# Biases as whole rows turned on TensorE, raw weights a step later, 32 blocks without a loop, in a two-layer kernel

## The chip, the cores and the metric

The kernel runs on one core of a Trainium2 chip. The core has TensorE (PE; PEld is its weight load), VectorE (DVE), ScalarE (ACT), GpSimd (POOL) and SyncE (SP), which here only issues loads and stores. The time is device microseconds (us) of one execution; lower is better.

## The reference, cut to what matters

The input is 8 batches of 1024 tokens of 256 numbers. Layer 0 adds a state-space scan and a mixture of experts (MoE) with 8 experts, two for each token; layer 1 adds an attention whose softmax runs over an axis of length one, so that it comes to a sum over tokens, and a second MoE. The change lies around that second MoE:

```
logits = xt @ wg; topv, topi = top_k(softmax(logits), 2)
disp[topi, pos] += xt                    # 8 experts, at most 2048 rows each, in order
h = relu(disp @ w1 + b1)                 # w1: 8 x 256 x 1024, b1: 8 x 1024
y = h @ w2 + b2                          # w2: 8 x 1024 x 256
out = sum_k gate_k * y[topi_k, pos_k]
```

All of it is float32. Of a product's two operands each is split into a high and a low part, and three products of the parts are added.

## The kernel before, in words

The five engines each run a program of their own, and semaphores order them; every order is written out by hand.

**The end of layer 0** (from line 455 on SP) goes through 16 half batches of 512 tokens. For half batch n SP loads two things one or two steps ahead: the turned rows (`turned_in(n)`, line 455, into `xT4`, whose two buffers the profile names `xT` and `pair`) and the rows of the two experts of each token (`yl`, line 494, two buffers). It issues them when VectorE has read the buffer (`yl_read`) and TensorE has used the other (`gu4_ps`). VectorE adds the experts' rows (`end_experts`, line 1845, once for each of the two), sums (`end_sum`, L1856), takes the statistics of the layer norm, chooses the two experts of the next MoE (`end_choose`) and finds their places (`end_slots`). TensorE does the products and turns; `end_logits` makes the logits in bank 7, ScalarE copies them (`end_lt`), `end_lx` turns them (L1337), ScalarE copies again (`end_lg`, L941). In iteration n it is the logits of n - 1. GpSimd computes the norm's power (`pows`, L628) and sends each token's row to its place in DRAM by an indirect store (`put1`, L643), at most ten for an iteration.

**The first expert's weights.** `w1_raw` and `w2_raw` lie where the first half of the normalized rows (`xn`) lay. They can be loaded only when these rows have been sent; GpSimd says so by `half_dispatched`. SP waits for it at n == 13, behind the loads of half batch 13, and then issues two loads of `w1_raw` (L499), one of `w2_raw` (L500) and that of the biases (L501). The biases are wanted as a column for each expert and each 128 hidden units: `b1c[128, 8, 8]`. The load takes them from DRAM in that order, so each number is a run of its own, 8192 of four bytes. All four count on `first_in`; ScalarE waits for 64 of it (four loads of 16) and makes the high parts of the weights (L968), VectorE the low parts (L1973).

**The 32 blocks.** Each expert has four blocks of 512 rows. For a block n, `up2` on TensorE (L1400) makes 8 column blocks j of 128 hidden units, six matmuls each, in two banks by turns; it waits for `hf`, by which ScalarE has emptied the bank. ScalarE's `hidden` (L991) adds the bias and takes the relu into `hf`, two buffers; it waits for `h_lo`, by which VectorE has emptied that buffer. VectorE's `hidden` makes the high and low parts (`hTh`, L2005; `hTl`, L2006). `down2` (L1413) makes 96 matmuls, and VectorE's `results` add them up (L2014, L2019). `low` and `high` prepare the rows of the next block. GpSimd loads and splits the next expert's weights, and gathers and stores the partial sums.

The loops over these blocks differ from engine to engine. TensorE has a loop of three trips over two experts (eight blocks each), and the last two experts are written out behind it. ScalarE has seven trips of one expert. VectorE has the first two experts written out, then a loop of two trips over two experts, then the last two written out.

Of the kernel before, what the change touches and what calls it, by code (L numbers as in the profile page):

```python
# [34 lines left out]
def bass_ssm_moe_then_attention_moe(  # L35
# [3 lines left out]
    f32, f32r, bf16 = mybir.dt.float32, mybir.dt.float32r, mybir.dt.bfloat16  # L39
    u32, i32 = mybir.dt.uint32, mybir.dt.int32  # L40
    ALU, ACT, AX = mybir.AluOpType, mybir.ActivationFunctionType, mybir.AxisListType
    ds = bass.ds

    P = 128
    NB, S, D = x_in.shape
# [5 lines left out]
    NG = D // CG  # L51
    DK = D // P
    E, _, I = wg_in.shape
    H = w1_in.shape[2]
    HK = H // P
# [26 lines left out]
    with ctx:  # L82
        def sb(name, shape, dt=f32, c=ctx):
            return c.enter_context(nc.sbuf_tensor(name, shape, dt))

        def pb(name, shape, dt=f32, c=ctx):
            return c.enter_context(nc.psum_tensor(name, shape, dt))
# [5 lines left out]
        def sem(name):  # L93
            if name not in sems:
                sems[name] = ctx.enter_context(nc.semaphore(name))
            return sems[name]


        ident = sb("ident", [P, P])
# [124 lines left out]


        cE = ExitStack()
        sb("wdgap", [P, NB, D], f32, cE)
        pair = sb("pair", [P, 2, DK, 4 * P], f32, cE)
        gT4 = pair[:, 1, :, :]
        sl4 = sb("sl4", [P, 4 * P], f32, cE)  # L230
# [59 lines left out]
        b1c = sb("b1c", [P, E, HK], f32, cF)  # L290
# [6 lines left out]
        bank = [pb(f"bank{i}", [P, 512]) for i in range(8)]  # L297
# [86 lines left out]
        def _(sp):  # L384
# [4 lines left out]
            with nc.allow_non_contiguous_dma(reason="small"):  # L389
# [64 lines left out]
                def turned_in(n):  # L454
                    sp.dma_start(xT4[n % 2][:, :, :, :].rearrange("p (h a) k m -> p h (a k m)", h=2),  # L455
                                 xts[2 * n:2 * n + 2].rearrange("h p a k m -> p h (a k m)")).then_inc(sem(f"turned{n % 2}"), 16)
# [22 lines left out]
                sp.wait_ge(sem("rows_stored"), 2)  # L479
                sp.wait_ge(sem("consts1"), 1)  # L480
                sp.dma_start(wg1[:, :, 0:E], wgate_in.rearrange("(k p) e -> p k e", p=P)).then_inc(sem("wg1_in"), 16)

                def store(b):

                    sp.wait_ge(sem("att_add"), b + 1)
                    sp.dma_start(o_v[b], yb[:, b * TB:(b + 1) * TB, :]).then_inc(sem("residual_out" if b else "batch0_out"), 16)

                for n in range(2 * NB):
                    if n >= 2:

                        sp.wait_ge(sem("yl_read"), n - 1)
                        sp.wait_ge(sem("gu4_ps"), n - 1)
                        turned_in(n)
                    sp.dma_start(yl[:, n % 2, :, :, :], y_h[n]).then_inc(sem(f"yl_in{n % 2}"), 16)
                    if n == 13:

                        sp.wait_ge(sem("half_dispatched"), 1)
                        for k in range(DK):
                            sp.dma_start(w1_raw[:, k, :], w1_v[0, k]).then_inc(sem("first_in"), 16)  # L499
                        sp.dma_start(w2_raw[:, :, :], w2_v[0]).then_inc(sem("first_in"), 16)  # L500
                        sp.dma_start(b1c[:, :, :], b1_in.rearrange("e (k p) -> p e k", p=P)).then_inc(sem("first_in"), 16)  # L501
                for b in range(NB // 2):
                    store(b)

# [246 lines left out]
        def _(act):  # L751
# [186 lines left out]

            def end_lg(n):
                act.wait_ge(sem("lx1_ps"), n + 1)  # L940
                nc.scalar.activation(lg1[:, 4 * n:4 * n + 4, :], bank[7][:, 3 * P:4 * P].rearrange("p (t e) -> p t e", t=4)[:, :, 0:E],  # L941
                                     ACT.Copy).then_inc(sem("lg1"), 1)

# [17 lines left out]
            for j in range(2):  # L961
                end_nT(2 * NB - 1, j)
            end_lt(2 * NB - 1)
            end_lg(2 * NB - 1)

            for hi, raw, k in ((w1h0, w1_raw, 1), (w2h0, w2_raw, 2)):
                act.wait_ge(sem("first_in"), 64)
                nc.scalar.activation(hi[:, :, :], raw[:, :, :], ACT.Copy).then_inc(sem("w_high"), 1)  # L968

            act.sem_inc(sem("hf"), 2)  # L970
            act.wait_ge(sem("first_in"), 64)
            nc.scalar.activation(warm[:, :], part[:, :], ACT.Sigmoid)

            def high(n):
# [38 lines left out]
        def _(pe):  # L1013
# [320 lines left out]

            def end_lx(n):
                pe.wait_ge(sem("lt1"), n + 1)
                nc.tensor.transpose(bank[7][:, 3 * P:4 * P], lt1[:, :], ident[:, :]).then_inc(sem("lx1_ps"), 1)  # L1337

            def end_ranks(u):
# [39 lines left out]
            n = 2 * NB - 1  # L1379
# [3 lines left out]
            end_rows(n, 1)  # L1383
            end_logits(n)
            end_lx(n)
            end_att(2, NB - 1)
            end_ranks(NU - 1)
# [3 lines left out]
            def up2(e, n, r):  # L1391
                pe.wait_ge(sem("w_split"), e * 4 + 2)
                pe.wait_ge(sem("fTl"), n * 2 + 2)
                for j in range(HK):
                    pe.wait_ge(sem("hf"), n * HK + (j + 1))
                    o, w = bank[2 + j % 2], j * P
                    first = True
                    for k in range(DK):
                        for wt, xx in ((w1h, fTh), (w1l, fTh), (w1h, fTl)):
                            last = nc.tensor.matmul(o[:, :], wt[r][:, k, w:w + P], xx[:, k, :], start=first, stop=(k == DK - 1 and xx is fTl))  # L1400
                            first = False
                    last.then_inc(sem("h_ps"), 1)

            def down2(e, n, r, par):
                pe.wait_ge(sem("w_split"), e * 4 + 4)
                pe.wait_ge(sem("fy_free"), n + 1)
                for j in range(HK):
                    pe.wait_ge(sem("h_lo"), n * HK + (j + 3))
                    for a in range(4):
                        o = bank[4 + 2 * par + a // 2][:, (a % 2) * D:(a % 2 + 1) * D]  # L1410
                        hh, hl = hTh[:, j, a * P:(a + 1) * P], hTl[:, j, a * P:(a + 1) * P]
                        for i, (x, y) in enumerate(((hh, w2h), (hh, w2l), (hl, w2h))):
                            last = nc.tensor.matmul(o, x, y[r][:, j, :], start=(j == 0 and i == 0 and a % 2 == 0),  # L1413
                                                    stop=(j == HK - 1 and i == 2), skip_group_check=True)
                last.then_inc(sem("f_ps"), 1)

            def block2(e, eh2, r, jb, last=False):
                n = e * 4 + jb
                up2(e, n, r)
                down2(e, n, r, jb % 2)  # L1420

            pe.wait_ge(sem("att_add"), NB)
            with pe.Fori(0, E // 2 - 1) as t:
                for r in range(2):
                    for jb in range(4):
                        block2(t * 2 + r, None, r, jb)
            for r in range(2):
                for jb in range(4):
                    block2(E - 2 + r, None, r, jb, r == 1 and jb == 3)

        @block.vector
        def _(dve):
# [641 lines left out]
```

## Time and profile before

| what | us |
|---|---|
| median of three timed runs | 1570.58 (1567.73 to 1576.33) |
| profiled execution, and its span | 1579.96, 1578.3 |
| TensorE busy in the span | 1447.4 (92%) |
| VectorE, GpSimd, ScalarE busy | 1061.9, 847.2, 634.6 |
| from the first to the last product of the 32 blocks | 826.7 to 1564.5 |
| a block: up, down | 11.19, 11.5 |

The timed runs and the profiled execution are different executions, so durations of the trace are to be held against the profiled one. Of the profile's views, the chain of waits follows the span back from its last instruction, each piece being what released the next one; the table of waits adds up who stood for whom; a timeline gives the instructions of an engine in order, runs of like ones merged, and in brackets how long the engine stood before and for what. L12 is line 12 of the kernel; SPq is an issue of a load by SP; "issue" is time in which an engine waited for nothing that the profile shows.

### The profile page before, as it was taken

The page shows a single profiled execution, that of the slowest core. Times are in us where ns is not written, and L with a number is a line of the kernel's source. Part 1 is how long each engine was busy: PE and PEld are TensorE (multiplying, and loading weights), DVE is VectorE, ACT ScalarE, POOL GpSimd, SP SyncE. Part 2 cuts the span into 40 slices and gives each one's busy share as a digit, 9 for nine tenths or more (in the row PEclk, how much of TensorE's full clock was granted, in tenths as well). Part 3 has the DMA queues.
Part 4 walks back from the last instruction along what each step waited for, and adds up shares of the span by engine and source line. Part 5 has one row for each costly group of instructions (what it writes and reads, how often), then busy time and mean ns, then how long its engine had stood idle before and what let it go on. Part 6 is the DMA issues. An engine that isn't in the chain of part 4 may idle for free.

```text
span 1578.3 us, 34672 instructions
## 1 busy us (share of the span) xinstructions
PE 1447.4 (92%) x11141; PEld 1232.7 (78%) x11143; DVE 1061.9 (67%) x2605; ACT 634.6 (40%) x1441; POOL 847.2 (54%) x789
## 2 busy tenths in 40 slices
PE   6788899999999989996739999999999999999996
PEld 6687888777777766664528899899888889989995
DVE  5664112267777757885886777869787796977773
ACT  4855013356666656774423223222322232332231
POOL 2127776366666624775643645546464545646442
PEclk8999669999999999998869999999999999999998
DMA  7624659855556455667276534352352435345311
GB/s 204 227 85 128 193 169 282 234 189 183 183 172 193 150 178 181 205 228 181 105 223 171 115 69 110 75 99 71 95 114 64 76 91 111 81 100 115 72 45 37
DMA packets 241895, 221.05 MB, mean 140 GB/s; under 512 B 119756, under 2 KB 199700, under 8 KB 241768
## 3 DMA queue, kind: packets, MB, share of 16 engines
q1 hardware_dynamic: 196488, 118.63, 30.4%
q0 software_dynamic: 41168, 100.43, 19.7%
q8 instruction: 84, 1.38, 0.4%
q10 hardware_dynamic: 4112, 0.26, 0.2%
q14 instruction: 43, 0.35, 0.1%
HBM read 133.14 MB, written 87.84 MB: 140 GB/s over the span
## 4 chain that ended last, share of the span: by engine, by line
PE 52%; DVE 6%; SPq 2%; issue 2%; DMA 1%; ACT 1%; POOL 1%; DVEq 0%; POOLq 0%; ACTq 0%
PE bank L1413 23%; PE bank L1400 23%; PE bank L1304 1%; PE bank L1309 1%; PE bank L1292 1%; SPq L501 1%; DVE xn L1845 1%; SPq L455 1%; DMA yl<-expert_rows 1%; PE bank L1318 1%; DVE yb L1871 1%; DVE yb L1856 1%; DVE est L1816 1%; PE bank L1354 1%; PE bank L1283 0%
## 5 line engine op out<-in xcount | busy, mean ns | idle before, releaser
L991 ACT ACTIVATE hf<-bank,b1c 128x512 f32<-128x512 f32 x256 | 176.3, 689 | 452.4 <-PE bank L1400 366.1
L1413 PE MATMUL bank<-w2h,hTl 128*128 128x256 f32 x1024 | 290.0, 283 | 0.0
L1413 PE MATMUL bank<-w2l,hTh 128*128 128x256 f32 x1024 | 290.0, 283 | 0.0
L1413 PE MATMUL bank<-w2h,hTh 128*128 128x256 f32 x1024 | 290.0, 283 | 0.0
L2006 DVE TENSOR_TENSOR hTl<-hf,hTh 128x512 fp32r<-128x512 f32 x256 | 239.0, 934 | 8.8
L1400 PE MATMUL bank<-fTh,w1h 128*128 128x512 f32 x512 | 206.8, 404 | 29.5 <-DVE fTl L1997 24.6
L698 POOL DMA_INDIRECT fp<-out_dram,idxu x128 | 144.0, 1125 | 165.1 <-issue 88.0
L706 POOL DMA_INDIRECT out_dram<-fp,idxu x128 | 130.6, 1020 | 189.4 <-DVEq L2022 158.0
L1400 PE MATMUL bank<-fTl,w1h 128*128 128x512 f32 x512 | 203.8, 398 | 0.0
L1400 PE MATMUL bank<-fTh,w1l 128*128 128x512 f32 x512 | 202.9, 396 | 0.0
L608 POOL DMA_INDIRECT expert_rows<-ey,eidx x136 | 143.7, 1057 | 109.5 <-DVE ey L1772 72.9
L1413 PEld LDWEIGHTS bank<-w2l,hTh 128*128 128x128 f32 x1024 | 196.6, 192 | 1.4
L1413 PEld LDWEIGHTS bank<-w2h,hTh 128*128 128x128 f32 x1024 | 196.6, 192 | 1.4
L1413 PEld LDWEIGHTS bank<-w2h,hTl 128*128 128x128 f32 x1024 | 196.6, 192 | 0.0
L2005 DVE CAST hTh<-hf 128x512 fp32r<-128x512 f32 x256 | 135.5, 529 | 66.2 <-ACT hf L991 63.7
L588 POOL DMA_INDIRECT dispatched<-xn,slot_u x128 | 126.2, 986 | 68.6 <-issue 43.5
L643 POOL DMA_INDIRECT dispatched<-xn,slot x128 | 125.7, 982 | 57.0 <-issue 35.5
L1218 PE MATMUL bank<-wgu,eT 128*128 x544 | 141.1, 382 | 0.4 <-DVE eh L1761 0.2
L1400 PEld LDWEIGHTS bank<-fTh,w1h 128*128 128x128 f32 x512 | 97.6, 191 | 51.5 <-issue 30.3
L1400 PEld LDWEIGHTS bank<-fTl,w1h 128*128 128x128 f32 x512 | 97.4, 190 | 25.1
L1218 PEld LDWEIGHTS bank<-wgu,eT 128*128 128x128 f32 x544 | 101.6, 190 | 18.4 <-issue 5.1
L1400 PEld LDWEIGHTS bank<-fTh,w1l 128*128 128x128 f32 x512 | 97.8, 191 | 22.0
(296 smaller groups left out, 2600.4 us busy)
## 6 DMA issues: line engine op xcount, KB each, us to landing
er<-dispatched SPq DMA_DIRECT2D x34, 518.0 KB, 5.6
th<-conv_kernels SPq DMA_DIRECT2D x32, 512.0 KB, 6.7
yl<-expert_rows SPq DMA_DIRECT2D x16, 1024.0 KB, 7.9
fq<-dispatched SPq DMA_DIRECT2D x128, 128.0 KB, 4.0
turned_rows<-xt SPq DMA_DIRECT2D x32, 256.0 KB, 2.6
xr<-in_L_attn_x_dram SPq DMA_DIRECT2D x16, 512.0 KB
out_dram<-yb SPq DMA_DIRECT2D x8, 1024.0 KB, 6.9
wr<-in_L_ffn_w_dram POOLq DMA_DIRECT2D x14, 512.0 KB, 7.3
```

The costliest lines, as they stand in the source:

```text
L455: sp.dma_start(xT4[n % 2][:, :, :, :].rearrange("p (h a) k m -> p h (a k m)", h=2), xts[2 * n:2 * n + 2].rearrange("h p a k m -> p h (a k ...
L588: nc.gpsimd.indirect_dma_start(disp, bass.IndirectOffsetOnAxis(ap=slot_u[:, i, k:k + 1], axis=0), xn[:, i, :], None).then_inc(sem("dispatc ...
L608: nc.gpsimd.indirect_dma_start(yexp, bass.IndirectOffsetOnAxis(ap=eidx[:, r, a, :], axis=0), ey[:, r, a, :], None).then_inc(sem(f"e_out{r} ...
L643: nc.gpsimd.indirect_dma_start(disp, bass.IndirectOffsetOnAxis(ap=slot1[:, i, k:k + 1], axis=0), xn[:, i, :], None).then_inc(sem(f"seconds ...
L698: nc.gpsimd.indirect_dma_start(fp[:, par, j, :], None, o_rows, bass.IndirectOffsetOnAxis(ap=idxu[:, par, j, :], axis=0), bounds_check=N - ...
L706: nc.gpsimd.indirect_dma_start(o_rows, bass.IndirectOffsetOnAxis(ap=idxu[:, par, j, :], axis=0), fp[:, par, j, :], None, bounds_check=N - ...
L991: nc.scalar.activation(hf[:, j % 2, :], bank[2 + j % 2][:, :], ACT.Relu, bias=b1c[:, ds(e, 1), j]).then_inc(sem("hf"), 1)
L1218: last = nc.tensor.matmul(bank[2 + r][:, 0:2 * I], eT[:, r, k, :], w.rearrange("p o i -> p (o i)"), start=(k == 0), stop=(k == DK - 1))
L1400: last = nc.tensor.matmul(o[:, :], wt[r][:, k, w:w + P], xx[:, k, :], start=first, stop=(k == DK - 1 and xx is fTl))
L1413: last = nc.tensor.matmul(o, x, y[r][:, j, :], start=(j == 0 and i == 0 and a % 2 == 0), stop=(j == HK - 1 and i == 2), skip_group_check=True)
L2005: u.run(v.tensor_copy(hTh[:, j, :], hf[:, j % 2, :]))
L2006: v.tensor_tensor(hTl[:, j, :], hf[:, j % 2, :], hTh[:, j, :], ALU.subtract).then_inc(sem("h_lo"), 1)
```

## The change

The load of the biases is replaced by one of 64 whole rows of 128 numbers into `b1r`, issued behind the gate weights `wg1`, ahead of the loop over half batches. `b1r` takes up a space that was a gap (`wdgap`). In `end_lx(8)` TensorE turns it into a free part of bank 7, and in `end_lg(8)` ScalarE copies it from there to `b1c`, ahead of its copy of the logits. The three loads of raw weights are issued at n == 14 instead of 13, and `first_in` counts three loads. TensorE's loop over the blocks is written out: all 32 blocks stand one behind the other. The loops of the other engines stay.

```diff
--- before.py
+++ after.py
@@ -224,7 +224,7 @@
 
 
         cE = ExitStack()
-        sb("wdgap", [P, NB, D], f32, cE)
+        b1r = sb("b1r", [P, NB, D], f32, cE)[0:E * HK, 0, 0:P]
         pair = sb("pair", [P, 2, DK, 4 * P], f32, cE)
         gT4 = pair[:, 1, :, :]
         sl4 = sb("sl4", [P, 4 * P], f32, cE)
@@ -479,6 +479,7 @@
                 sp.wait_ge(sem("rows_stored"), 2)
                 sp.wait_ge(sem("consts1"), 1)
                 sp.dma_start(wg1[:, :, 0:E], wgate_in.rearrange("(k p) e -> p k e", p=P)).then_inc(sem("wg1_in"), 16)
+                sp.dma_start(b1r, b1_in.rearrange("e (k p) -> (e k) p", p=P)).then_inc(sem("b1_in"), 16)
 
                 def store(b):
 
@@ -492,13 +493,12 @@
                         sp.wait_ge(sem("gu4_ps"), n - 1)
                         turned_in(n)
                     sp.dma_start(yl[:, n % 2, :, :, :], y_h[n]).then_inc(sem(f"yl_in{n % 2}"), 16)
-                    if n == 13:
+                    if n == 14:
 
                         sp.wait_ge(sem("half_dispatched"), 1)
                         for k in range(DK):
                             sp.dma_start(w1_raw[:, k, :], w1_v[0, k]).then_inc(sem("first_in"), 16)
                         sp.dma_start(w2_raw[:, :, :], w2_v[0]).then_inc(sem("first_in"), 16)
-                        sp.dma_start(b1c[:, :, :], b1_in.rearrange("e (k p) -> p e k", p=P)).then_inc(sem("first_in"), 16)
                 for b in range(NB // 2):
                     store(b)
 
@@ -938,6 +938,8 @@
 
             def end_lg(n):
                 act.wait_ge(sem("lx1_ps"), n + 1)
+                if n == 8:
+                    nc.scalar.activation(b1c[:, :, :].rearrange("p e k -> p (e k)"), bank[7][:, 2 * P:2 * P + E * HK], ACT.Copy).then_inc(sem("b1c"), 1)
                 nc.scalar.activation(lg1[:, 4 * n:4 * n + 4, :], bank[7][:, 3 * P:4 * P].rearrange("p (t e) -> p t e", t=4)[:, :, 0:E],
                                      ACT.Copy).then_inc(sem("lg1"), 1)
 
@@ -964,11 +966,12 @@
             end_lg(2 * NB - 1)
 
             for hi, raw, k in ((w1h0, w1_raw, 1), (w2h0, w2_raw, 2)):
-                act.wait_ge(sem("first_in"), 64)
+                act.wait_ge(sem("first_in"), 48)
                 nc.scalar.activation(hi[:, :, :], raw[:, :, :], ACT.Copy).then_inc(sem("w_high"), 1)
 
+            act.wait_ge(sem("b1c"), 1)
             act.sem_inc(sem("hf"), 2)
-            act.wait_ge(sem("first_in"), 64)
+            act.wait_ge(sem("first_in"), 48)
             nc.scalar.activation(warm[:, :], part[:, :], ACT.Sigmoid)
 
             def high(n):
@@ -1334,6 +1337,9 @@
 
             def end_lx(n):
                 pe.wait_ge(sem("lt1"), n + 1)
+                if n == 8:
+                    pe.wait_ge(sem("b1_in"), 16)
+                    nc.tensor.transpose(bank[7][:, 2 * P:2 * P + E * HK], b1r, ident[0:E * HK, 0:E * HK])
                 nc.tensor.transpose(bank[7][:, 3 * P:4 * P], lt1[:, :], ident[:, :]).then_inc(sem("lx1_ps"), 1)
 
             def end_ranks(u):
@@ -1420,13 +1426,9 @@
                 down2(e, n, r, jb % 2)
 
             pe.wait_ge(sem("att_add"), NB)
-            with pe.Fori(0, E // 2 - 1) as t:
-                for r in range(2):
-                    for jb in range(4):
-                        block2(t * 2 + r, None, r, jb)
-            for r in range(2):
+            for e in range(E):
                 for jb in range(4):
-                    block2(E - 2 + r, None, r, jb, r == 1 and jb == 3)
+                    block2(e, None, e % 2, jb, e == E - 1 and jb == 3)
 
         @block.vector
         def _(dve):
```

## Rows read from the trace of the kernel before

**Rows 1.** The chain of waits, 690 to 840 us: start, length, what.

```profile
714.20 16.84 SPq L501
...
731.15 12.28 SPq L455
743.47 6.24 DMA yl<-expert_rows
```

**Rows 2.** Waits, 712 to 752 us: waiter <- releaser, total us, times, longest.

```profile
DVE xn L1845 <- DMA yl<-expert_rows: 14.8, 1, 14.8
```

**Rows 3.** Stretches: length, engines' busy us, TensorE's granted clock (PEclk), DMA, GB/s.

```profile
735.00:750.00 15.00, 3.43 (x9) 1.63 (x8) 0.28 (x1) 3.57 (x7) 3.84 (x4) 0.67 0.80 213
...
1383.00:1564.00 181.00, 181.00 (x1150) 163.64 (x1149) 130.40 (x250) 53.15 (x86) 85.14 (x72) 1.00 0.32 75
```

**Rows 4.** The chain of waits after 8, 16 and 24 blocks.

```profile
1011.12 2.39 issue
1013.51 12.83 PE bank L1400 x48
...
1196.80 2.55 issue
1199.35 13.01 PE bank L1400 x48
...
1382.82 11.19 PE bank L1400 x48
```

**Rows 5.** VectorE's timeline, 690 to 830 us: start, length, instruction, [idle before, releaser].

```profile
690.03 0.69 DVE L1837 TENSOR_TENSOR hT<-sl,bank 128x512 f32<-128x512 f32 x1 [0.22 <-DVE enb L1830]
...
712.34 1.69 DVE L1845 SCALAR_TENSOR_TENSOR xn<-yl,gates,xn 128x256 f32<-128x256 f32 x4 [0.15 <-DVE evar L1824]
...
726.34 1.69 DVE L1845 SCALAR_TENSOR_TENSOR xn<-yl,gates,xn 128x256 f32<-128x256 f32 x4 [0.15 <-DVE evar L1824]
...
749.72 1.68 DVE L1845 SCALAR_TENSOR_TENSOR xn<-yl,gates,xn 128x256 f32<-128x256 f32 x4 [14.79 <-DMA yl<-expert_rows]
...
766.01 1.29 DVE L1856 TENSOR_TENSOR yb<-xn,bank 128x512 f32<-128x512 f32 x2 [0.61 <-PE bank L1309]
```

**Rows 6.** SP's timeline, 660 to 830 us (its issues of loads).

```profile
712.36 1.28 SPq L499 DMA_DIRECT2D w_raw<-in_L_ffn_w_dram  x2
```

**Rows 7.** Part 6 of the page: loads, KB each, median us to landing.

```profile
yl<-expert_rows SPq DMA_DIRECT2D x16, 1024.0 KB, 7.9
```

**Rows 8.** GpSimd's timeline, 690 to 830 us.

```profile
739.03 0.96 POOL L643 DMA_INDIRECT dispatched<-xn,slot  x1 [0.30 <-issue]
755.04 1.04 POOL L628 TENSOR_TENSOR erstd<-evar,half_neg 128x4 f32<-128x4 f32 x1 [15.05 <-DVEq L1825]
```

**Rows 9.** SP's timeline, 545 to 612 us.

```profile
562.58 0.37 SPq L481 DMA_DIRECT2D wg<-in_L_ffn_wg_dram  x1
563.00 1.01 SPq L494 DMA_DIRECT2D yl<-expert_rows  x2
```

**Rows 10.** TensorE's timeline, 655 to 700 us.

```profile
687.11 0.33 PE L1337 MATMUL bank<-ident,lt 128*128 128x128 f32 x1 [0.41 <-ACT lt L937]
```

**Rows 11.** ScalarE's timeline, 655 to 700 us.

```profile
687.47 0.20 ACT L941 ACTIVATE lg<-bank 128x32 f32<-128x32 f32 x1 [0.42 <-PE bank L1337]
...
688.98 0.60 ACT L923 ACTIVATE sl<-bank 128x512 f32<-128x512 f32 x1
```

**Rows 12.** VectorE's timeline after 12 and after 16 blocks.

```profile
1108.81 0.43 DVE L2005 CAST hTh<-hf 128x512 fp32r<-128x512 f32 x1 [0.43 <-DVE fp L2019]
...
1197.83 1.66 DVE L2019 SCALAR_TENSOR_TENSOR fp<-bank,grow,fp 128x256 f32<-128x256 f32 x4
1202.85 0.43 DVE L2005 CAST hTh<-hf 128x512 fp32r<-128x512 f32 x1 [3.36 <-ACT hf L991]
1203.31 0.69 DVE L2006 TENSOR_TENSOR hTl<-hf,hTh 128x512 fp32r<-128x512 f32 x1
```

**Rows 13.** ScalarE's timeline after 16 blocks.

```profile
1201.27 0.69 ACT L991 ACTIVATE hf<-bank,b1c 128x512 f32<-128x512 f32 x1 [6.51 <-PE bank L1400]
```

## The prediction, on record before the run

> **What bounds the kernel now.** I read the chain of waits first. It shows one stage in which TensorE alone ends everything, the 32 blocks of the second MoE, and ahead of it a stage where VectorE mostly sets the pace, with one place where neither engine is the link. There the chain runs through SP: the bias load is issued for 16.84 us, the next load of turned rows takes another 12.28 us to get out, and the expert rows behind it land 6.24 us later [rows 1]. The reader is to see that three links of SP and DMA in a row carry over 35 us of the chain. The table of waits for this stretch then says what the chain lost: VectorE stood 14.8 us before the first instruction of its half batch 14 [rows 2]. The stretches show TensorE idle too (3.43 us busy of 15) and its mean granted clock down at 0.67 [rows 3]. In the block stage TensorE is busy without a gap (181.00 of 181 us, clock 1.00, in the last eight blocks [rows 3]). The chain there has only two holes, put down to "issue", 2.39 us after eight blocks and 2.55 us after sixteen, each followed by a slow first product (12.83 and 13.01 us where an undisturbed one takes 11.19); after 24 blocks there is none [rows 4]. Those are the two places where TensorE's loop jumps back; after 24 it falls through into written-out code. So the change touches two things on the path: the wait before half batch 14 and the two jumps.
>
> **The loads of half batch 14.** Removed: the bias load of 8192 single numbers with its 16.84 us of issue and the 12.28 us that the next load stood behind it [rows 1]. Moved: three loads of raw weights (2 MB), from ahead of the loads of half batch 14 to behind them. SP may issue those once `yl_read` and `gu4_ps` have reached 13. VectorE's last read of half batch 12 begins at 712.34 and takes 1.69 us, so at about 714.1 [rows 5]. The semaphore `half_dispatched` had come by 712.36, when SP issued the first raw weights [rows 6], so it is not late a step later either. Issue at 714.2; a `yl` load lands in 7.9 us [rows 7]: 722 to 724. VectorE wants it at 749.72 less 14.79, so 734.93 [rows 5]. Slack 11 us; the whole wait goes: **-14.8 us**.
>
> What is late next? First, the loads of half batch 15 now stand behind the raw weights in SP's queue. They may go when the read of half batch 13 ends, at 726.34 + 1.69 = 728.0 [rows 5]; SP is done issuing raw weights by 718 (1.28 us for two [rows 6] and about as much for the third). An estimate from the `yl` row, 2 MB at 7.9 us a megabyte, has the weights landed by 733, and `yl` 15 by 741 even if it waits for all of them. VectorE wants it at 766.01 - 0.61 - 1.68 = 763.7 in the old time, 748.9 in the new [rows 5, 7]. Hidden; without that cover each us late would cost one. Second, POOL, which sends tokens out row by row and was nearly without a pause: its last send before the old wait ends at 739.99, its next instruction then stood 15.05 us until 755.04 [rows 8]. Moved up by 14.8 us that instruction is wanted at 740.25, so POOL is ready 0.3 us before; it doesn't eat the gain, though a larger gain would stop there. TensorE's colder clock after the wait made VectorE stand 0.61 us at 766.01 [rows 5]; that may go as well: 0 to -0.6 us, taken as 0.
>
> **The biases the new way.** SP issues one more load, 64 rows of 512 bytes, between the gate weights and the first `yl` load. The gate weights' issue is the nearest row: 0.37 us, 0.42 us until the next [rows 9]. VectorE waits for that `yl`, so it counts: +0.4 us (from 0.3 to 1.0, what two `yl` issues take). TensorE's turn sits in `end_lx(8)`, ahead of the turn of the logits, on the chain. That matmul stands at 0.33 us in the timeline [rows 10], pipelined with its neighbours; the new one is half as wide: +0.1 us, bounds 0 and 0.33. Its wait on `b1_in` is for a load issued over 120 us before, so nothing behind it on TensorE's queue is held. ScalarE's extra copy of 128x64 is near the 0.20 us of the 128x32 copy that follows it [rows 11]; table load and Silu queue behind. The Silu ended at 689.58 and VectorE's product that uses it began at 690.03, paced by VectorE itself [rows 5, 11]: 0.45 us of cover for about 0.3, so 0; without the cover 0.2 us. Dropping `first_in` from 64 to 48 costs nothing: ScalarE reads the weights after the last half batch's logits, so later than the 751 us that 766.01 becomes [rows 5], and they land by 733.
>
> **TensorE's loop written out.** The jump after eight blocks cost 2.39 us idle and 12.83 - 11.19 = 1.64 us of slower matmuls behind it: **-4.0 us**. The second cost 2.55 + 1.82 = 4.37 us [rows 4]. But VectorE has a loop of its own over the same two experts, entered at block 8 and jumping back at block 16 only. There its results end at 1197.83 + 1.66 = 1199.49 and its next instruction begins at 1202.85, though ScalarE's `hf` had been done at 1201.96; at an ordinary boundary the pause is 0.43 us [rows 12, 13]. So VectorE's own jump took some 3.3 us, hidden behind TensorE's. With TensorE's jump gone it shows. Counted from TensorE's boundary (1196.80) VectorE resumes at +6.05; its first pair (0.46 us to the second, 0.69 us [rows 12]) is done at +7.2; ScalarE needs a buffer that this frees, and 0.69 us [rows 13], until +7.9; and TensorE's fifth column block (j = 4), due at +5.6 (four eighths of 11.19), needs that bank. It stands 2.3 to 2.4 us, and a pause of this length cost 1.6 to 1.8 us of clock both times in [rows 4]. So of 4.37 us about 4.0 come back in another place: **-0.4 us**, bounds 0 and -4.4 (VectorE's fetch being quicker when TensorE's isn't in flight).
>
> The Trainium skill (Runtime: NRT & Kernel Launch, "Instruction fetch mechanics") says that a taken branch to code outside the pages held makes an engine wait for the fetch, while code run in sequence is fetched ahead. By that rule TensorE's two pauses go and VectorE's stays: the sum below. If VectorE's 3.36 us were, as the row's label has it, only a wait for `hf`, the second jump would give its whole 4.37 us and the sum would be 22.7; the 0.9 us between the end of `hf` and VectorE's start speak for the rule.
>
> **The sum.** -14.8 + 0.4 + 0.1 - 4.0 - 0.4 = -18.7 us against the profiled execution (1579.96 us, span 1578.3): 1561.3, span about 1559.6. The timed runs of before lie lower, 1570.58 in the median (1567.73 to 1576.33). The difference of 9.4 us can't be placed, so the same 18.7 us are taken off the median: **1551.9 us**.
>
> **The rivals.**
> (a) Both jumps are won whole, as VectorE's jump stays hidden: 4.0 us more, 1547.9 us, and 1547.3 with the 0.6 us of the colder clock. For it: its fetch may be quicker without a second one in flight. Against it: 3.3 us would have to fall below 1.
> (b) The profile makes the many-number load dearer than it is in a timed run. If all 9.4 us by which the profiled execution is longer lie in that wait, the gain is 9.3 us: 1561.3. For it: the one place with thousands of tiny packets is there. Against it: the timed runs spread over 8.6 us among themselves.
> (c) The wait only moves: the raw weights hold up half batch 15 as they did 14, and only the loop's gain is left, 18.7 - 14.8 = 3.9 us: 1566.7. Against it the 8 us of slack above, and that no load of single numbers is in the queue any more.
> (d) Slower: the code of 16 more blocks, once run through without a loop, isn't fetched ahead in time. Price 2.4 us for each uncovered fetch [rows 4]; from eight such fetches in 32 blocks the gain is used up, and at one a block the time is 1551.9 + 32 x 2.4 = 1629. Against it: the last eight blocks are written out already, and TensorE has no gap in their 181 us [rows 3].
>
> **How the numbers follow.** Forecast 0.62 (own range 1549 to 1556), (a) 0.13, (b) 0.14, (c) 0.07, (d) 0.04. About 0.5% (7.9 us) is what a measurement of this kernel can tell from no change. The forecast, (a) and two thirds of (b) are faster by more: 0.85; the rest of (b) and (c) within it: 0.11; (d) slower: 0.04. The range reaches from just under (a) to just over (b): 1546 to 1562.
>
> **What would show it.** In the profile after: no SP issue over 2 us ahead of half batch 14; VectorE without a long wait on `yl` between steps 12 and 15; TensorE's blocks 8 and 24 beginning without a pause; in block 16 a pause of 2 to 2.5 us not at the boundary but inside the first product, with ScalarE waiting on `hTl` and VectorE's `hTh` 3 us after its results. No pause there means (a). The prediction is wrong if VectorE waits on `yl` or TensorE on `xT` or `pair` at half batch 15, if POOL holds back the layer norm's power, or if "issue" gaps appear in the written-out blocks.

## The result, and the profile after

The changed kernel takes 1563.42 us in the median of its runs (1558.17 to 1567.04), beside 1576.89 us (1567.73 to 1584.86) for the kernel before. The ratio is 0.9914 with an interval of 0.9896 to 0.9932: 13.5 us faster (10.7 to 16.4). Forecast were 1551.9 us, with a range to 1562, and a gain of 18.7 us.

The page's first part for the changed kernel has a span 12.9 us shorter than the 1578.3 before, and TensorE's busy time the same (1447.4 before): only idle time went.

```profile
span 1565.4 us, 34406 instructions
...
PE 1447.3 (92%) x11142; PEld 1235.1 (79%) x11144; DVE 1061.7 (68%) x2605; ACT 634.9 (41%) x1442; POOL 849.8 (54%) x789
```

All comparisons below are made in three stages: the head, up to the issue of the gate weights (562.58 before [rows 9]); the stretch from there to the first product of the 32 blocks; and the blocks, from that product to the start of VectorE's last results. The head holds nothing of the change. SP's timeline of the changed kernel, first around that issue, then around half batches 14 and 15:

```profile
566.44 0.37 SPq L481 DMA_DIRECT2D wg<-in_L_ffn_wg_dram  x1
566.85 0.56 SPq L482 DMA_DIRECT2D b1r<-in_L_ffn_b_dram  x1
...
719.38 0.36 SPq L455 DMA_DIRECT2D xT<-turned_rows  x1
719.79 0.47 SPq L495 DMA_DIRECT2D yl<-expert_rows  x1
720.30 1.37 SPq L500 DMA_DIRECT2D w_raw<-in_L_ffn_w_dram  x2
721.72 1.02 SPq L501 DMA_DIRECT2D w_raw<-in_L_ffn_w_dram  x1
733.50 6.04 SPq L455 DMA_DIRECT2D pair<-turned_rows  x1
739.59 1.68 SPq L495 DMA_DIRECT2D yl<-expert_rows  x1
```

The head ended 3.86 us later in this execution. The loads of half batch 14 go out at once, ahead of the raw weights. But the next load behind the weights (`pair`, half batch 15) still takes 6.04 us to issue, though no load of single numbers is left in the queue. This line is where the forecast's account of the wait first looks wrong.

VectorE's timeline, the rows that answer to [rows 5] (last use of the experts' rows of half batches 12 and 13, first use of 14's, the sum behind the first use of 15's), and to [rows 12] behind them:

```profile
717.61 1.69 DVE L1847 SCALAR_TENSOR_TENSOR xn<-yl,gates,xn 128x256 f32<-128x256 f32 x4 [0.15 <-DVE evar L1826]
...
731.73 1.69 DVE L1847 SCALAR_TENSOR_TENSOR xn<-yl,gates,xn 128x256 f32<-128x256 f32 x4 [0.15 <-DVE evar L1826]
...
740.40 1.67 DVE L1847 SCALAR_TENSOR_TENSOR xn<-yl,gates,xn 128x256 f32<-128x256 f32 x4 [0.17 <-DVE slot L1925]
...
756.10 1.28 DVE L1858 TENSOR_TENSOR yb<-xn,bank 128x512 f32<-128x512 f32 x2
...
1184.67 1.66 DVE L2021 SCALAR_TENSOR_TENSOR fp<-bank,grow,fp 128x256 f32<-128x256 f32 x4
1189.65 0.43 DVE L2007 CAST hTh<-hf 128x512 fp32r<-128x512 f32 x1 [3.31 <-issue]
```

Where 14.79 us of wait on `yl` stood in brackets, 0.17 stand now. Counted from the gate weights, 726.34 has become 731.73 (163.76 to 165.29, so 1.53 us later) and 749.72 has become 740.40 (187.14 to 173.96, so 13.18 earlier): 14.7 us between the two. At the first product of the blocks 12.83 us are left. The 0.61 us before 766.01 are gone too.

The stretches, against [rows 3], show TensorE 14.13 us busy of 15 where it had 3.43, at the full clock where it had 0.67, and the last eight blocks as dense as before:

```profile
735.00:750.00 15.00, 14.13 (x86) 10.41 (x84) 12.92 (x53) 9.03 (x20) 11.54 (x13) 1.00 0.74 245
1370.00:1551.00 181.00, 181.00 (x1148) 163.41 (x1147) 130.64 (x251) 53.15 (x86) 85.11 (x72) 1.00 0.32 76
```

In the chain of waits, after 8, 16 and 24 blocks, against [rows 4]:

```profile
1002.27 11.19 PE bank L1406 x48
...
1186.71 2.73 issue
1190.11 0.70 DVE hTl L2008
1190.99 0.70 ACT hf L994
1191.73 7.40 PE bank L1406 x24
1199.13 11.52 PE bank L1419 x96
...
1392.70 11.19 PE bank L1406 x48
```

Block 8 begins without a pause. In block 16 the pause is back, but inside the first product: the second half of its 48 matmuls takes 7.40 us, where half of 11.19 is 5.6. TensorE's own timeline names the releaser:

```profile
1191.73 0.53 PE L1406 MATMUL bank<-fTh,w1h 128*128 128x512 f32 x1 [2.21 <-ACT hf L994]
```

This is the step that the forecast foretold at the fifth column block (2.3 to 2.4 us), with VectorE 3.31 us behind its results.

### The profile page after: what moved, and what is told of

Same layout as the page of the kernel before. It is cut to its first block, busy times and chain, and to the rows that moved or that the text cites. A ratio compares the mean times of both kernels' runs of the same rounds, so it can differ in the third digit from the quotient of the medians.

```text
span 1565.4 us, 34406 instructions
## 1 busy us (share of the span) xinstructions
PE 1447.3 (92%) x11142; PEld 1235.1 (79%) x11144; DVE 1061.7 (68%) x2605; ACT 634.9 (41%) x1442; POOL 849.8 (54%) x789
## 4 chain that ended last, share of the span: by engine, by line
PE 51%; DVE 8%; issue 2%; ACT 1%; DMA 0%; POOL 0%; DVEq 0%; SPq 0%; ACTq 0%; POOLq 0%
PE bank L1419 23%; PE bank L1406 23%; DVE xn L1847 2%; PE bank L1312 1%; PE bank L1307 1%; DVE yb L1858 1%; DVE est L1818 1%; PE bank L1295 1%; DVE yb L1873 1%; PE bank L1321 1%; PE bank L1360 1%; DMA yl<-expert_rows 0%; PE bank L1286 0%; DVE oh L1888 0%; DVE qa L1885 0%
## 5 line engine op out<-in xcount | busy, mean ns | idle before, releaser
L608 POOL DMA_INDIRECT expert_rows<-ey,eidx x136 | 143.7, 1057 | 109.3 <-DVE ey L1774 72.3
```

Of the source, the lines that this page charges most:

```text
L608: nc.gpsimd.indirect_dma_start(yexp, bass.IndirectOffsetOnAxis(ap=eidx[:, r, a, :], axis=0), ey[:, r, a, :], None).then_inc(sem(f"e_out{r} ...
```

## The experiments

**Which edit does what.** TensorE's loop put back in the changed kernel, and the loop alone written out in the kernel before:

```diff
@@ loads_only, against after
-            for e in range(E):
-                for jb in range(4):
-                    block2(e, None, e % 2, jb, e == E - 1 and jb == 3)
+            with pe.Fori(0, E // 2 - 1) as t:
+                for r in range(2):
+                    for jb in range(4):
+                        block2(t * 2 + r, None, r, jb)
+            for r in range(2):
+                for jb in range(4):
+                    block2(E - 2 + r, None, r, jb, r == 1 and jb == 3)
@@ loop_only, against before: these lines the other way round
```

> The changed kernel with TensorE's loop over the blocks put back (three trips, the last eight blocks written out): the biases' rows and the later raw weights alone. By the traces' stages (theory 1) the stretch from the gate weights' issue to the first product of the blocks is 12.8 us shorter than before and the blocks take their 737.9 us as before: about 12.8 us faster, ratio near 0.992. If the profile makes the load of single numbers dearer than it is in a timed run (theory 2, rival b of the prediction), the trace still shows 12 to 13 us but the timed gain is 5 to 9 us.

> The kernel before with TensorE's 32 blocks written out and nothing else. Theory 1: the pause after eight blocks goes (4.0 us), the one after sixteen goes and VectorE's own jump shows inside block 15 or 16 for about 4.0 us, so the blocks take 734.0 us instead of 737.9 and the wait of 14.8 us before half batch 14 stays: 3.9 us faster, ratio near 0.9975, hardly apart from 1. If the loop's gain shrinks in timed runs too, it is 0 to 2 us. If the written-out code itself cost something, there would be pauses named issue at other block starts.

Measured: loads alone 1565.39 us, ratio 0.9904 (0.9879 to 0.9929); loop alone 1576.08 us, 0.9978 (0.9956 to 0.9999). So the loads carry the gain and the loop is worth 3.5 us (0.2 to 7.0).

**Why the wait was there: a square of two edits.** Row biases with the raw weights at the old place, and the old four loads at the new place:

```diff
@@ raw_at_13, against after
-                    if n == 14:
+                    if n == 13:
@@ cols_at_14, against before
-                    if n == 13:
+                    if n == 14:
```

> The changed kernel with the three raw weight loads back at n == 13, ahead of the loads of half batch 14; the biases stay whole rows. Theory 1 (the wait was the load of single numbers, not the 2 MB of weights): SP's turned rows of half batch 14 are held some 6 us behind the weights, as those of half batch 15 are now, but land before VectorE wants them; no wait on yl over 1 us, the stretch from the gate weights' issue to the first product stays at 250 to 252 us, the same time as the changed kernel. If the weights were what held the loads up, VectorE waits 5 us or more on yl before half batch 14 and the stretch is 256 or longer.

> The kernel before with its four loads, the biases still single numbers, issued at n == 14 instead of 13; TensorE's loop stays. Theory 1: the wait moves to half batch 15: 16.8 us of issue and 12.3 us of the next load put the yl load out at about 747 (time of the trace of before) and down at 754, against 749 wanted, so VectorE waits about 5 us there instead of 14.8: 9 to 10 us faster than before, the stretch about 254 us. If the later place alone were the cure, the wait is gone and the stretch is 250 to 251 us.

Measured: 1570.63 us (0.9961, 0.9939 to 0.9983) and 1569.28 us (0.9963, 0.9944 to 0.9983). Neither edit alone takes the wait away, so neither the single numbers alone nor the place alone was the cause. With row biases at n == 13, first SP's timeline, then the waits, then SP's DMA queue, q1, from 720 to 724 and from 728 to 732 us (packets, MB, and the time of these packets as a share of the time of 16 engines):

```profile
717.66 15.79 SPq L455 DMA_DIRECT2D xT<-turned_rows  x1
```

```profile
DVE xn L1847 <- DMA yl<-expert_rows: 11.2, 1, 11.2
```

```profile
q1 hardware_dynamic: 595, 0.76, 102.3%
```

```profile
q1 hardware_dynamic: 50, 0.20, 16.6%
```

There is no load of single numbers ahead of L455, and it is held 15.79 us all the same; VectorE waits 11.2. At first q1 is full (over 100%, as the times of overlapping packets add up): from 720 to 724 us most of its packets are those of 1 KB of `w2_raw`. Later it is down at 16.6% though loads stand in it, and its 50 packets of 0.20 MB are of 4 KB each, rows of `w1_raw`. Over the four windows of 4 us from 716 on its share was 32.4, 102.3, 45.6 and 16.6%. With the single numbers at n == 14, SP's timeline and the waits:

```profile
713.63 4.79 SPq L501 DMA_DIRECT2D b1c<-in_L_ffn_b_dram  x1
724.65 19.60 SPq L455 DMA_DIRECT2D pair<-turned_rows  x1
```

```profile
DVE xn L1845 <- DMA yl<-expert_rows: 7.3, 1, 7.3
```

The same bias load, 16.84 us of issue in [rows 1], is issued in 4.79 us here, and the load after it, now that of half batch 15, is held 19.60. VectorE's wait has moved to half batch 15 with it. So these durations of an issue are not the price of that load: they are the time until the queue has room.

**What held the queue.** The source of `w1_raw` is `w1_v[0, k]`, indexed q, i, h with q = 4 outermost. Each of the two loads split into four, one for each q:

```diff
@@ raw_at_13_wide, against raw_at_13 (the total of first_in becomes 144)
-                            sp.dma_start(w1_raw[:, k, :], w1_v[0, k]).then_inc(sem("first_in"), 16)
+                            for q in range(4):
+                                sp.dma_start(w1_raw[32 * q:32 * q + 32, k, :], w1_v[0, k, q]).then_inc(sem("first_in"), 16)
@@ before_wide: the same in before (the total becomes 160)
```

> The changed kernel with the raw weights back at half batch 13, as in the run that had them there (VectorE waited 11.2 us on yl, SP's next load of turned rows was held 15.8 us), but each of the two loads of the first layer's weights issued as four loads, one for each quarter of the partitions (outer index q of 4). Theory: a load whose source has an outer dimension of 4 is spread over only a few of the 16 DMA engines, so 1 MB goes out at a quarter of the rate and holds the queue. Then SP's hold falls from 15.8 to under 6 us, the wait on yl from 11.2 to 0 to 4 us, the stretch from the gate weights' issue to the blocks' first product from 260.9 to 251 to 255 us, and the time lies 6 to 10 us under before instead of 6. Rival: it is the sheer 2 MB beside POOL's row-by-row sends; then hold and wait stay within 3 us of 15.8 and 11.2, the stretch stays 258 to 262 us, and the ratio stays near 0.996.

Measured: 1561.67 us, 0.9901 (0.9871 to 0.9931), as fast as the changed kernel, with the raw weights at the old place. SP's timeline, and the queue from 716 to 720 us:

```profile
714.78 3.64 SPq L501 DMA_DIRECT2D w_raw<-in_L_ffn_w_dram  x8
...
718.98 0.88 SPq L455 DMA_DIRECT2D xT<-turned_rows  x1
```

```profile
q1 hardware_dynamic: 305, 0.86, 83.1%
```

The same bytes from the same place: the hold falls from 15.79 to 0.88 us, VectorE's wait from 11.2 to none, and q1 is at 83.1, 72.3, 76.4 and 64.0% in the four windows from 716 on. The sheer 2 MB, the rival, is out. The Trainium skill (DMA: Bandwidth & Descriptors, "Why a DMA increments its semaphore by 16 and not by 1") says that a load runs on the largest number of engines up to 16 that divides the slowest dimension of both its sides. By that rule the old load had 4 of 16 engines and the split ones have 16. The 16.6% agree, under a quarter once the rows of `w1_raw` are alone in the queue. So do the records of the single packets, of which each has a start and a duration. Of the 256 rows of 4 KB no more than 5 are under way at a time in raw_at_13, and they take 20.3 us (717.2 to 737.6). In raw_at_13_wide up to 18 are under way, and they take 7.0 us (715.8 to 722.7). The other traces with the old loads (before, cols_at_14, after) have at most 5 too, those with the split ones (before_wide and after_wide, both below) 17 and 16. The records don't name the engines.

The single numbers had still to be judged by themselves. The kernel before with nothing changed but the split:

> The kernel before, its bias load of 8192 single numbers and its place at half batch 13 untouched; only the two loads of the first layer's raw weights are issued as eight, one for each quarter of the partitions. Theory A (the weight loads alone held the queue): SP's next load is held under 4 us, VectorE doesn't wait on yl (under 2 us), the stretch from the gate weights' issue to the blocks' first product falls from 261 to 265 us to 250 to 253 us, a ratio near 0.991. Theory B (the single numbers have a part of their own, as forecast): the bias load still takes over 10 us to issue or the load behind it is still held over 8 us, the wait on yl stays at 5 to 15 us, and the ratio is 0.994 to 1.0.

Measured: 1565.69 us, 0.9933 (0.9914 to 0.9953). SP's and VectorE's timelines, and the queue from 724 to 728 us:

```profile
714.54 0.88 SPq L502 DMA_DIRECT2D b1c<-in_L_ffn_b_dram  x1
715.51 11.32 SPq L455 DMA_DIRECT2D xT<-turned_rows  x1
```

```profile
736.91 1.67 DVE L1846 SCALAR_TENSOR_TENSOR xn<-yl,gates,xn 128x256 f32<-128x256 f32 x4 [4.08 <-DMA yl<-expert_rows]
```

```profile
q1 hardware_dynamic: 5088, 0.04, 84.2%
```

The truth lies between the two theories. The bias load is issued in 0.88 us, not 16.84, but its tiny packets then fill the queue (5088 packets for 0.04 MB, 84.2% of the engines) and hold the next load for 11.32 us. Of that VectorE sees 4.1. So the single numbers by themselves make VectorE wait 4.1 us, the narrow weight loads by themselves 11.2, both together 14.8, and neither (raw_at_13_wide) none. The trace of the kernel before shows the same order: rows of `w1_raw` from 713.8 to 735.3 us, and the packets of single numbers from 732 to 744. So of [rows 1] the 16.84 us fall to the weight loads ahead of the bias load, and the 12.28 us in the main to the single numbers.

**VectorE's jump.** VectorE's 32 blocks written out as well:

```diff
@@ vector_out, against after
-            for r in range(2):
-                for jb in range(4):
-                    block2(r, r, jb)
-            with dve.Fori(1, E // 2 - 1) as t:
...
-                    block2(E - 2 + r, r, jb, r == 1 and jb == 3)
+            for e in range(E):
+                for jb in range(4):
+                    block2(e, e % 2, jb, e == E - 1 and jb == 3)
```

> The changed kernel with VectorE's loop over the blocks written out as well. If VectorE's jump is what TensorE waits for after fifteen to sixteen blocks (theory 1), that pause goes with its colder clock: the blocks take 730.0 us instead of 734.0, 4.0 us faster than the changed kernel. If the pause comes from something else at that place (GpSimd's loop, which jumps near it, or ScalarE's), it stays and the blocks take 734.

Measured: 1560.57 us, 0.9872 (0.9847 to 0.9897). VectorE at the same boundary:

```profile
1185.76 1.66 DVE L2021 SCALAR_TENSOR_TENSOR fp<-bank,grow,fp 128x256 f32<-128x256 f32 x4
1187.76 0.43 DVE L2007 CAST hTh<-hf 128x512 fp32r<-128x512 f32 x1 [0.34 <-DVE fp L2021]
```

0.34 us instead of 3.31, and the blocks take 729.7 us instead of 734.0 (729.2 to 729.5 in three later profiles with this loop written out): the jump was the cause.

**How much a jump of TensorE costs.** Two more profiles of the kernel before:

> The kernel before once more, for a second profile of it. The stretch from the gate weights' issue to the first product takes 264 us again, with a wait of 14 to 15 us on yl; the jumps of TensorE's loop pause 2.2 to 2.6 us each, and the clock behind them costs anything from 0.3 to 1.8 us, so the blocks take 735 to 738 us; the stretch ahead of the gate weights' issue differs from the first profile's 562.6 us by some us.

> The kernel before, a third profile. If the clock lost behind TensorE's pauses depends on where they fall, the first product behind the jump takes anywhere from 11.4 to 13.0 us and the blocks 735 to 738 us; if the 12.8 and 13.0 us of the first profile are the rule, it shows these again. The wait on yl before half batch 14 is 13 to 16 us either way.

They took 1572.87 and 1580.08 us. The chain of the second profile after eight blocks, with the stretch behind its pause:

```profile
1006.39 2.39 issue
1008.78 11.46 PE bank L1400 x48
```

```profile
1008.80:1012.00 3.20, 3.20 (x14) 2.61 (x15) 0.57 (x2) 0.69 (x1) 2.00 (x2) 1.00 0.13 46
```

The chain of the third after eight and after sixteen:

```profile
1012.47 2.23 issue
1014.70 12.95 PE bank L1400 x48
...
1198.10 2.47 issue
1200.57 11.57 PE bank L1400 x48
```

And in the first profile, the stretch behind the pause of [rows 4]:

```profile
1013.60:1017.00 3.40, 3.40 (x9) 2.73 (x10) 0.00 (x0) 0.34 (x1) 2.00 (x2) 0.57 0.12 43
```

The pause is 2.2 to 2.6 us each time. What follows is not fixed: the granted clock behind it is 0.57 (near the lower of the two levels, 1.2 GHz) in one execution and 1.00 (2.4 GHz) in another, after pauses of the same 2.39 us, and the first product takes 11.46 or 12.83 us. Over the twelve jumps of TensorE in these three profiles and in those of loads_only, cols_at_14 and before_wide, the pause was 2.0 to 2.6 us, and with what follows a jump cost 2.3 to 4.4. In one of them, in the second profile after sixteen blocks, VectorE's own jump of 3.54 us already showed behind TensorE's pause of 2.43.

**The level, and a version faster than both.** The changed kernel twice more:

> The changed kernel once more, beside the others on one chip. Theory 1: 13 to 17 us faster than before, the sum of the two parts alone; its profile's stages repeat (end of layer 0 from the gate weights' issue to the first product 251.3 us, blocks 734.0 us), while the stretch ahead of the gate weights' issue, which the change doesn't touch, varies by some us from one profile to the next. If that stretch is always near 566.4 us with the change and near 562.6 without, the change costs 3.9 us there by a way not yet seen.

> The changed kernel once more, in more rounds, to pin the gain. The stages of the traces so far (12.8 us before the blocks, 1.4 to 3.9 us in them) add up to 14 to 17 us, so a ratio of 0.989 to 0.991. Rival, the sum as predicted: 18.7 us, a ratio of 0.988 or less.

Measured: 1559.38 us (0.9877, 0.9848 to 0.9906) and 1564.21 us (0.9911, 0.9880 to 0.9942). The fastest candidate has VectorE's loop written out, the biases' load issued behind the second `yl` load and their turn put off to the end of layer 0:

```diff
@@ all_out_turn_late, against vector_out
-                sp.dma_start(b1r, b1_in.rearrange("e (k p) -> (e k) p", p=P)).then_inc(sem("b1_in"), 16)
...
+                    if n == 1:
+                        sp.dma_start(b1r, b1_in.rearrange("e (k p) -> (e k) p", p=P)).then_inc(sem("b1_in"), 16)
...
+            pe.wait_ge(sem("b1_in"), 16)
+            pe.wait_ge(sem("x1_sum"), 2 * NB)
+            nc.tensor.transpose(bank[4][:, 0:E * HK], b1r, ident[0:E * HK, 0:E * HK]).then_inc(sem("b1_ps"), 1)
...
+            act.wait_ge(sem("b1_ps"), 1)
+            nc.scalar.activation(b1c[:, :, :].rearrange("p e k -> p (e k)"), bank[4][:, 0:E * HK], ACT.Copy).then_inc(sem("b1c"), 1)
```

> The changed kernel with VectorE's loop written out, the biases' load behind the yl load of half batch 1, and their turn and copy at the end of layer 0, where TensorE and ScalarE stand anyway. Theory 1: the blocks take 729.7 us; the 0.5 us of the extra issue ahead of the first yl and the 0.2 us of the turn go, so the stretch to the first product takes 249.5 to 250.5 us; about 5 us faster than the changed kernel, ratio to before near 0.987. If VectorE's jump hid nothing in timed runs, the ratio equals that of the changed kernel within 0.1%.

> The changed kernel with VectorE's 32 blocks written out too and the biases' load and turn moved to where nothing waits, again, beside the changed kernel on one chip. From the stages (2.0 us before the blocks, 4.8 us in them) it lies 5 to 8 us under the changed kernel, a ratio of 0.984 to 0.987 against before. Rival: the 1.4 to 9.5 us seen between them so far are the spread of the first 560 us; then it lies within 2 us of the changed kernel.

Measured: 1553.9 us (0.9859, 0.9832 to 0.9886) and 1559.71 us (0.9882, 0.9846 to 0.9919). Beside the second, the changed kernel took 1564.21: 4.5 us, a little under the 5 to 8 expected and about the 4.7 us by which the blocks are shorter. The changed kernel and this version were then run with the split weight loads:

> The changed kernel with the weight loads split, beside the two others on one chip. No wait to be taken away there, so the same time as the changed kernel, ratio 0.989 to 0.992, with SP's hold of 6 us gone. Rival: it gains 2 us or more, so the queue behind the weights still cost something that the waits don't show.

> The version with both loops written out, the biases' turn put off, and now the weight loads split as well, in their later place. If the slack of half batch 15 was used up by the slow weight loads, SP's load of pair behind them is no longer held for 6 us and yl lands over 5 us before VectorE wants it; the time stays within 3 us of the version without the split (ratio 0.983 to 0.988), as that wait was only 0.7 us. Rival: eight issues instead of two delay SP and cost 1 to 3 us.

Measured: 1558.48 us (0.9883, 0.9864 to 0.9901) and 1558.46 us (0.9879, 0.9861 to 0.9898). Here the two don't differ, though the blocks again do (733.6 and 729.5 us): a few runs can't resolve 4 us. The changed kernel without the split was not in this set, so whether the split gains 2 us there stays open; the stretch and the blocks are 249.7 and 733.6 us, against 250.7 and 734.0 in the mean without it. What the split does is plain in the traces. In the third run of the changed kernel, VectorE at half batch 15 stood:

```profile
747.88 1.67 DVE L1847 SCALAR_TENSOR_TENSOR xn<-yl,gates,xn 128x256 f32<-128x256 f32 x4 [0.68 <-DMA yl<-expert_rows]
```

and with the split SP's load at this place is no longer held:

```profile
727.22 0.38 SPq L455 DMA_DIRECT2D pair<-turned_rows  x1
```

The stages of all profiles, in us (`yl`: VectorE's wait):

| run | head | stretch | blocks | `yl` |
|---|---|---|---|---|
| before; again; third | 562.6; 561.0; 563.3 | 264.1; 261.3; 264.7 | 737.9; 735.3; 736.8 | 14.8; 13.8; 16.0 |
| loop_only | 563.1 | 263.8 | 733.9 | 14.9 |
| raw_at_13 | 564.5 | 260.9 | 733.1 | 11.2 |
| cols_at_14 | 558.7 | 257.2 | 735.5 | 7.3 |
| before_wide | 559.7 | 252.4 | 736.0 | 4.1 |
| after; again; third | 566.4; 560.4; 560.0 | 251.3; 250.4; 250.3 | 734.0; 733.9; 734.0 | 0; 0; 0.7 |
| loads_only | 572.9 | 250.2 | 734.9 | 0 |
| raw_at_13_wide | 564.1 | 250.5 | 734.0 | 0 |
| after_wide | 559.8 | 249.7 | 733.6 | 0 |
| vector_out | 567.5 | 251.3 | 729.7 | 0 |
| all_out_turn_late; 2; wide | 556.5; 562.5; 564.7 | 248.7; 251.6; 250.2 | 729.2; 729.3; 729.5 | 0; 0.7; 0 |

## Why the prediction was wrong

**The level: the step that failed first.** The 18.7 us were taken off the median of three runs, 1570.58, against the profiled execution's 1579.96. That median was low: with nine more runs it was 1576.89, and four later sets of the kernel before gave 1580.02, 1575.46, 1578.44 and 1577.49. This makes 6.3 of the 11.5 us by which the forecast fell short. The same sum from the profiled execution gave 1561.3, 2.1 us from the result, but with some luck: its gain was 5.2 us too large, and the profiled execution lay 3.1 us above 1576.89. The head makes part of the scatter: it moves by 16 us (556.5 to 572.9) between executions in which nothing of it was changed. It holds 6.0 of the 7.0 us between the first two profiles of the changed kernel, but only 1.6 of the 7.1 between the first two of the kernel before. Why executions differ wasn't settled.

**The size: 18.7 forecast, 13.5 timed (10.7 to 16.4).** By the means of the three profiles of each kernel, the stretch gave 263.4 - 250.7 = 12.7 us and the blocks 736.7 - 734.0 = 2.7: 15.4 in all. Forecast were 14.3 and 4.4. So of the 5.2 us missing, 1.6 are in the stretch and 1.7 in the blocks; the other 1.9, between the stages and the timed runs, lie inside the interval. By the forecast's own terms:

- *The wait before half batch 14, -14.8.* The size was right (14.7 us between 726.34 and 749.72 of old and their new times). Its cause was not. The forecast charged both the 16.84 and the 12.28 us of [rows 1] to the load of single numbers. Both are time that the queue took to give room: the first behind the weight loads, the second in the main behind the single numbers. The row biases alone left 11.2 us of wait (raw_at_13).
- *What is late next, slack 8 us.* This was the step whose failure cost nothing by luck. The estimate that 2 MB of weights land in 15.8 us, from the `yl` row [rows 7], took for granted that they move as `yl` does. The last of their packets ended at 748.2 us in the changed kernel, 744.4 by the old head, where 733 was forecast. SP was held 6.04 us at half batch 15. In the second profile of the changed kernel that `yl` landed 0.5 us before VectorE read it, and in two traces (the third of the changed kernel, the second of the fastest version) VectorE waited 0.7 us on it: the slack was used up. Rival (c), half batch 15 held up as 14 was, came close.
- *The biases the new way, +0.5.* The issue took 0.56 us, against 0.4. Early in half batch 13 the changed kernel is 1.0 us behind, in the mean of three profiles of each. The step with the turn makes some of that: from the first read of half batch 11 to that of 12 VectorE takes 16.4 us in all six profiles with the old biases, and 16.7 in all eight with the early turn, so 0.3 us where 0.1 was forecast. ScalarE's copy took 0.22 us, as forecast. A later turn didn't show a sure gain: that step took 16.4, 16.4 and 16.7 us with it, and the stretches (248.7, 251.6, 250.2) lie around those of the early turn. The rest of the 1.6 us missing in the stretch comes at and behind half batch 15; behind it the three profiles of the kernel before differ by 1.8 us among themselves.
- *TensorE's first jump, -4.0, and the second, -0.4.* The pauses are fixed, the clock behind them is not. The forecast took 1.6 to 1.8 us of lost clock as the rule because both places of one trace showed it; of the ten looked at since, eight lost 0.3 to 0.6 us behind the pause (0.6 where VectorE's jump showed as well) and two 1.6 to 1.8. The two terms together measured 1.3 to 3.9 us over the three profiles of the kernel before, 2.7 in the mean, where 4.4 were forecast. What makes the clock fall in one execution and not in another stays open.
- *VectorE's jump showing in block 16.* It came as worked out: inside the first product, 2.21 us, TensorE waiting on ScalarE's `hf` and that on `hTl`. The Trainium skill (Runtime: NRT & Kernel Launch, "Instruction fetch mechanics") has a taken branch to code outside the pages held wait for the fetch, and straight code fetched ahead. By that rule writing out VectorE's loop takes the pause away; it did, 3.31 to 0.34 us.
- *The slower rival (d)* didn't occur: blocks 8 to 14, newly written out, follow one another in the chain without a gap (1002.27 to 1161.22 us), and TensorE is busy for 181.00 of 181 us in the last eight.
- *Rival (b)*, that the profile overstates the wait, has the time 1561.3, near the result, but its mechanism is not what the runs show: the stretch lost 12.7 us in the traces, and loads alone gained 15.2 us (11.2 to 19.1) in timed runs.

## What to carry to other kernels

A long issue in the queue's timeline names the load that was stuck, not the one that held it: look in short stretches at the share of the DMA engines that the queue uses meanwhile. If it falls under a quarter while loads stand in it, look at the outermost dimension of the loads issued just ahead. Splitting such a load so that each part's outer dimension is large can be worth more than moving it. And where a forecast must choose between a few timed runs and the profiled execution as its level, a stage that the change doesn't touch, compared between executions, tells by how much either can be off at least.

## What the runs showed of the hardware

- The same load of 8192 single numbers was issued in 0.88, 4.79 and 16.84 us, by what stood in the queue ahead of it (before_wide, cols_at_14, before); its packets then took 84.2% of the engines' time from 724 to 728 us in before_wide.
- Two loads of 512 KB with an outer dimension of 4, with one of 1 MB behind them, held the next load for 15.79 us (raw_at_13); the same bytes with the two as eight loads, for 0.88 (raw_at_13_wide). At most 5 of their 256 packets were under way at a time, against up to 18.
- A jump back cost TensorE a pause of 2.0 to 2.6 us and VectorE 3.3 to 3.5; behind TensorE's pause of the same 2.39 us the granted clock was 0.57 in one execution and 1.00 in another.
